# Exponentials' main columns: one 128x128 transposition by a permutation in place of four 32-column fp32 products

## What was changed

The constants get a permutation matrix whose first 32 columns pick the selected rows, in the order of `sel`, and whose other 96 columns pick the rest. One transposition of the 128 main columns of `expo` by that matrix replaces the four products by `sel`. It writes 128 columns of the bank instead of 32; the tail products overwrite 32 of them behind it, and the others are not read.

```diff
-C_ALL = C_CENTER + 128
+C_PERM = C_CENTER + 128
+C_ALL = C_PERM + 128
...
+    first = [int(np.argmax(c[:, C_SEL + n])) for n in range(NB)]
+    rest = [r for r in range(128) if r not in first]
+    for n, r in enumerate(first + rest):
+        c[r, C_PERM + n] = 1
     return c
...
+        perm = cst[:, C_PERM:C_PERM + 128]
...
             def transpose_exp(k, g):
                 pe.wait_ge(s_ex, k + 1)
-                for q in range(J):
-                    mm(ps_a[g][quadrant(q), 0:NB], expo[g][:, quadrant(q)], sel, start=True, stop=True,
-                       skip_group_check=True)
+
+                mm(bank[2 + g][:, 256:384], expo[g][:, 0:2 * SA], perm, start=True, stop=True, is_transpose=True,
+                   skip_group_check=True)
                 for i in range(NP):
                     last = mm(ps_a[g][rows_of(i, TC), NB:], expo[g][:, 2 * SA:], sel2, start=True, stop=True,
                               skip_group_check=True)
```

## What the kernel has to compute

```python
def attend(h):
    q = h @ Wq.T
    scores = jnp.einsum('bc,bsc->bs', q, context)
    alpha = jax.nn.softmax(scores, axis=-1)
    ctx = jnp.einsum('bs,bsc->bc', alpha, context)
    return jnp.tanh(jnp.concatenate([ctx, h], axis=-1) @ Wout.T + b_out)

def step(carry, x_t):
    h, c, attn = carry
    inp = jnp.concatenate([x_t, attn], axis=-1)
    gates = inp @ W_ih.T + b_ih + h @ W_hh.T + b_hh
    i, f, g, o = jnp.split(gates, 4, axis=-1)
    c = jax.nn.sigmoid(f) * c + jax.nn.sigmoid(i) * jnp.tanh(g)
    h = jax.nn.sigmoid(o) * jnp.tanh(c)
    attn = attend(h)
    return ((h, c, attn), attn)
...
x = x + xattn(layernorm(x), ctx_1024, ...)
x = x + moe_ffn(layernorm(x), ...)
```

## Baseline

| | |
|---|---|
| time, median of 3 runs | 1167.19 us (1165.28 to 1167.21) |
| profiled execution's own time | 1168.07 us |
| its span | 1166.3 us |
| TensorE matmul busy | 1110.9 us (95%), 31688 records |
| TensorE weight load busy | 788.1 us (68%) |
| VectorE busy | 753.3 us (65%) |
| ScalarE busy | 538.7 us (46%) |
| chain that ended last, by engine | PE 76%, DVE 13%, ACT 6%, issue 3% |
| mean granted TensorE clock | 0.999 |

### One profiled run, no edit

The page is one execution under the profiler, slowest core; times in us unless marked ns, Lnnn a source line. Parts: engine busy times, 40 slices in busy tenths (PEclk is TensorE's granted clock), DMA queues, the critical chain, the costliest instruction groups (busy, mean ns, idle before and its releaser), DMA issues.

```text
span 1166.3 us, 71526 instructions
## 1 busy us (share of the span) xinstructions
PE 1110.9 (95%) x31688; PEld 788.1 (68%) x31688; DVE 753.3 (65%) x3408; ACT 538.7 (46%) x1805; POOL 235.1 (20%) x583
## 2 busy tenths in 40 slices
PE   4999999999999999999999999999999999989998
PEld 2677777777777777777777777767777777754443
DVE  3566666666665666666666666666666666559998
ACT  1344444444444444444444444444444444449887
POOL 1001111111111111111111111111111111029997
PEclk9999999999999999999999999999999999999999
DMA  6111111111111111111111111111111111101222
GB/s 234 55 49 45 50 45 47 45 49 45 48 45 49 43 45 49 43 49 45 50 48 44 45 49 43 49 44 50 45 47 45 49 48 45 31 23 55 74 73 73
DMA packets 80742, 61.48 MB, mean 53 GB/s; under 512 B 9392, under 2 KB 75184, under 8 KB 79920
## 3 DMA queue, kind: packets, MB, share of 16 engines
q1 hardware_dynamic: 79712, 55.47, 15.4%
q10 hardware_dynamic: 720, 1.44, 0.4%
HBM read 35.91 MB, written 20.97 MB: 49 GB/s over the span
## 4 chain that ended last, share of the span: by engine, by line
PE 76%; DVE 13%; ACT 6%; issue 3%; DMA 1%; SPq 0%; POOL 0%; ACTq 0%
PE bank L875 17%; PE bank L850 14%; PE bank L950 9%; PE bank L868 8%; PE bank L831 7%; PE bank L770 7%; PE bank L838 5%; PE bank L883 3%; ACT tg L447 3%; DVE aw L606 3%; ACT tc L460 3%; DVE terms L598 3%; DVE hT L613 2%; DVE h L610 2%; DVE tg L601 2%
## 5 line engine op out<-in xcount | busy, mean ns | idle before, releaser
L850 PE MATMUL bank<-keys,hT 128*8 128x154 f32 (+3 forms) x8192 | 336.1, 295 | 18.1 <-DVE hT L613 12.6
L875 PE MATMUL bank<-vals,aw 128*8 128x128 f32 (+3 forms) x8192 | 297.5, 273 | 0.7 <-issue 0.5
L850 PEld LDWEIGHTS bank<-keys,hT 128*8 128x8 f32 (+3 forms) x8192 | 186.2, 89 | 109.1 <-DVE hT L613 63.4
L875 PEld LDWEIGHTS bank<-vals,aw 128*8 128x8 f32 (+3 forms) x8192 | 201.5, 88 | 5.2 <-issue 3.0
L440 ACT ACTIVATE expo<-masked,neg_max 128x154 f32<-128x154 f32 x256 | 108.9, 425 | 198.9 <-DVE neg_max L593 198.9
L447 ACT ACTIVATE tg<-bank 128x128 f32<-128x128 f32 x256 | 71.1, 278 | 119.8 <-PE bank L831 119.5
L617 DVE TENSOR_REDUCE den<-expo 128x1 f32<-128x154 f32 x256 | 79.0, 309 | 63.0 <-ACT expo L440 63.0
L470 ACT ACTIVATE ctx_attn<-bank,bo 128x32 f32<-128x32 f32 x256 | 73.7, 288 | 95.1 <-PE bank L883 94.6
L372 POOL TENSOR_TENSOR zsum<-zsum,z 128x128 f32<-128x128 f32 x63 | 28.7, 456 | 428.0 <-DVE z L646 428.0
L868 PE MATMUL bank<-tails,aw 128*8 128x128 f32 x2048 | 103.7, 274 | 10.6
L950 PE MATMUL bank<-zT,ew 128*128 128x512 f32 (+2 forms) x260 | 113.5, 588 | 0.3 <-DVE acc L727 0.2
(11 more groups left out here) (100 smaller groups left out, 1730.0 us busy)
## 6 DMA issues: line engine op xcount, KB each, us to landing
x_gate_rows<-x_rows SPq DMA_DIRECT2D x128, 128.0 KB, 1.9
x_gates<-x_gate_rows SPq DMA_DIRECT2D x256, 64.0 KB, 2.1
ctx_attn<-in_ctx_dup SPq DMA_DIRECT2D x4, 1024.0 KB, 13.6
xb<-in_x_tbd SPq DMA_DIRECT2D x64, 64.0 KB, 2.9
xo<-in_x_tbd SPq DMA_DIRECT2D x16, 256.0 KB, 2.5
out<-res SPq DMA_DIRECT2D x16, 256.0 KB, 2.0
xa<-in_x_tbd SPq DMA_DIRECT2D x63, 64.0 KB, 2.8
wf<-in_w_gates ACTq DMA_DIRECT2D x1, 832.0 KB, 13.5
```

Source lines behind the costliest of these rows:

```text
L850: last = mm(ps_row[g][rows_of(j, width), :], pair_of(hT[g], j * NP + i, i), keys[:, g * J * NP + j * NP + i, :], start=(i == NP - 1), stop ...
L875: last = mm(ps_val[g][rows_of(j, width), :], pair_of(aw[g], j * NP + i, i), vals[:, g * J * NP + j * NP + i, :], start=False, stop=(i == 0 ...
```

## Expected

TensorE was taken to bound the recurrent loop: 0.14 + 0.25 us added less 0.06 us removed is 0.33 us a turn, lowered to 0.31 us, 79 us over 256 turns. Predicted 1246 us, between 1206 and 1259 us.

## Measured

New time over old: 1.0602, so slower.

| | before | after |
|---|---|---|
| time, median | 1166.88 us (1165.28 to 1167.21, 4 runs) | 1235.55 us (1235.43 to 1236.0, 4 runs) |
| ratio | | 1.0602, 95% interval 1.0585 to 1.0619 |
| span of the profiled execution | 1166.3 us | 1233.8 us |
| TensorE matmul records | 31688 | 29896 |
| mean granted TensorE clock | 0.999 | 0.999 |

What follows compares the result with a forecast made beforehand.

Steps and rivals of the forecast that it cites:

- The loop is bound by TensorE and the lost time reaches the end: Recurrent loop: TensorE is busy most of every step, so a turn's gain or loss at the change counts 256 times.
- The four removed products hold TensorE for 0.06 us only: Four fp32 products of 32 columns, eight records, run side by side: from 606.60 to the tails at 606.66.
- The price read from another transposition of the kernel: Full transposition already between quadrant products: entering 0.14 us, 0.25 us to the following products, 0.39 us expected here too.
- The tail products' own distance to what follows: Behind the tail products: no cost counted; VectorE's placing of the weights waits for them, and they only move later.
- I see no slack that swallows it: Rest of the step: everything later, on every engine, waits directly or indirectly for the products behind the changed one.
- The deduction from 0.33 to 0.31 us a turn: A few hundredths of the 0.25 us going out may be that row's wait for the transposed state; 79 us likeliest.
- The other side: Weights load ahead, switching tiles is free, transposition takes under 0.11 us; about 1166 us; chance same 0.04, faster 0.03.

## Afterwards

### Why the prediction was right

Main cause: the full 128x128 transposition stands among products that write 32-row quadrants, and TensorE pays for changing the tile shape twice in each of the 256 turns. Each turn moves 128 main columns of the exponentials and, behind them, the tail columns (the tail products). Call the way in the distance from the start of the group ahead to the start of the main columns; in the first turn of a step that group is the second stretch of scores, in the second turn the values of the tails. Worked out from the traces, in us a turn: 0.11 more on the way in, 0.19 more from there to the tail products (0.258 for 0.066), 0.02 more behind them, 0.32 together. Of this the transposition's own price is 0.11 (issued twice, the kernel took 1263.7 us, 28.2 us more than the changed kernel's 1235.5 us), and the four products that it replaced gave back 0.07. What is left, about 0.28 us a turn or 70 us in all, is the change of shape.

That it is the shape and neither the transposition's mode nor its columns, these runs show:

- With an ordinary full-tile product of 32 columns in place of the transposition the kernel took 1256.4 us, more than with the transposition.
- With quadrant products of all 128 columns in its place it took 1199.2 us (one run).
- A full-tile product of 8 columns added to the kernel before cost 103.4 us (one run). The same weights and columns added as four quadrant products cost 37.6 us, of which only about 16 us lie in their place.
- The way in of the two turns is 0.91 and 0.99 us in all four kernels with a full tile there, whatever it computes, and 0.81 and 0.88 us in all three with quadrants alone.

What the change of shape takes away can be seen in part. Between products of one shape the next weights load while the array still works: the four products' load started 0.08 us ahead of them, and that of a second transposition behind a first 0.11 us ahead. At each change of shape the load starts only with its own product. The exponential that the transposition reads was done 0.25 us before its start in the turn looked at (644.31 to 644.56), so it was not what the load waited for. How much of the 0.28 us is the lost lead of the weights and how much is waiting for the array no run separates, and the split into 0.11 us going in and the rest going out takes the first transposition's own price to be that of the second.

Step by step:

- The loop is bound by TensorE and the lost time reaches the end. Held: 0.32 us a turn lost in place, 0.27 us in the time.
- The four removed products hold TensorE for 0.06 us only, because the quadrants run side by side. Held (0.072 and 0.060 us in the two turns).
- The price read from another transposition of the kernel, 0.14 us going in and 0.25 us going out. Going out held (0.258 us). Going in was mis-sized: 0.10 to 0.11 us.
- The tail products' own distance to what follows was put at nothing. It grew by 0.02 us a turn.
- "I see no slack that swallows it". This step failed in size: 0.05 us a turn, some 14 us in all, came back outside the place. A little over half is known: the kernel before had irregular delays between attention's transposition and the gates of both groups, 7.8 us in all, and the changed kernel has none.
- The deduction from 0.33 to 0.31 us a turn, for a wait that the row read might hold. The 0.258 us going out does not bear it out. It made up, by luck, for part of what the slack gave back. Set against the 0.31 us that gave 1246 us, the 0.27 us measured are 0.02 more for the deduction, 0.03 less going in, 0.02 more behind the tails and 0.05 less for the slack.
- The other side, in which the change of shape costs nothing and the transposition's own price decides. Its own price is 0.11 us, as four of them in a row had shown, and that alone is above the 0.07 us removed; the change of shape comes on top.

What became of the delays of before is less settled. TensorE waited for its own instructions for 17.5 us in the kernel with four narrow quadrant products added to each turn (33736 records in 1208 us, 27.9 a us) and for 2.5 us in the kernel before (27.2 a us). It did not wait for them in the loop of the kernels with fewer records a us: 26.5 with the wide quadrant products, 24.2 after the change, and 25.4 with the narrow full-tile product added, which has 512 records more than the kernel before. So the number of instructions alone does not make the delays. A limit on how fast they arrive fits, but no run varied this alone.

### What to carry to other kernels

Price a product on TensorE by the distance between the starts of its neighbours, not by its busy time or its number of instructions: here four fp32 quadrant products, in records of 197 ns each, hold the array for 0.06 us, and one transposition, a record of 328 ns, for 0.26 us. Among products that write 32-row quadrants, a full-tile instruction costs the change of shape in and out, here 0.28 us, on top of its own 0.11 us. So keep the shape, or put full-tile instructions side by side so that one change serves several: the second of two transpositions cost 0.11 us. If the kernel already has one such place, its row gives the price before anything is built, here within 0.04 us for each side.

### What the runs showed that I had not expected

- An ordinary fp32 full-tile product is dearer in such a place than an fp32 transposition: 0.34 us to the next group with 32 columns, and 0.32 us with only 8, against 0.26 us for the transposition with 128. It leaves two records and two full weight loads. The moved columns hardly matter there.
- A program with many small products meets a second loss: with 1024 small quadrant products added, TensorE's waits for issue rose from 2.5 to 17.5 us, up to 1.0 us at a time, and the group cost 37.6 us where its place shows 16 us. In the changed kernel these waits are gone, but so they are in the kernel with the narrow full-tile product added, which has more instructions. That fewer instructions buy anything is thus not shown.
